# Last stage of a graph-attention kernel rebuilt: 32-wide blocks as row and column tiles of TensorE, third layer with held weights

## The diff under test

Layer 2 now runs five full products and, in place of the eight mostly empty ones, four with 32 rows of weights (each from the partitions of its combination, into its own bank) and four with 32 columns (each into its own 32 partitions of bank 4). Layer 3 holds `w3` (widened to 32 columns) and streams the 512 nodes of `h2` past it, four combinations into four 32-partition strips of one bank; a ScalarE copy and four small products against a 0/1 matrix `fold` sum the strips into the node-major form of before. GpSimd now adds x (it did the residual sum); ScalarE makes `y` (112 columns of it) and the result by scale and bias; the mean and variance part is spread over rounds. All loops are unrolled, x has four buffers and the result four. The small weights are loaded, and `w1` prepared, during the first stage.

```diff
@@ finish: buffers
-        x = sb("x_in", [P, 2, C, D])
-        y = sb("y", [P, 2, C, D])
-        res = sb("res", [P, 2, C, D])
+        x = sb("x_in", [P, X, C, D])             # X, A, R, F = 4, 2, 4, 3; HEAD = 112
+        y = sb("y", [P, 2, C, HEAD])
+        res = sb("res", [P, R, C, D])
-        layer = banks[1:7]
+        layer = banks[0:5]
@@ gpsimd
-                    nc.gpsimd.tensor_tensor(res[:, s, 0:k, :], x[:, s, 0:k, :], y[:, s, 0:k, :], ALU.add
-                                            ).then_inc(d["res"], 1)
+                    for j in range(k):
+                        pool.wait_ge(d["scaled"], tiles(c) + j + 1)
+                        row = x[:, c % X, j, :].rearrange("p (a w) -> p a w", a=2)
+                        nc.gpsimd.tensor_tensor(row, row, row_halves(agg[:, c % A, j, :]), ALU.add).then_inc(d["x1"], 1)
@@ scalar
+                        nc.scalar.activation(y[:, c % 2, j, :], x[:, c % X, j, 0:HEAD], ACT.Identity,
+                                             bias=offset[:, c % 2, j:j + 1], scale=rstd[:, c % 2, j:j + 1]
+                                             ).then_inc(d["y"], 1)
...
+                        nc.scalar.activation(res[:, c % R, j, :], x[:, c % X, j, :], ACT.Identity,
+                                             bias=offset[:, c % 2, j:j + 1], scale=more[:, c % 2, j:j + 1]
+                                             ).then_inc(d["res"], 1)
...
+                for c in rounds(2, 1):
+                    if 0 <= c < ALL:
+                        relu1(c, size(c), (0, 1, 2, 3, 4))
+                    stage(c - 1, keep_outs)
+                    stage(c + 1, result)
+                    stage(c + 2, root)
+                    stage(c + 2, normal)
+                    stage(c + 1, features)
+                    stage(c, relu2)
@@ tensor
-                        if g < 4:
-                            pairs = ((g, g), (4 + g, 4))
-                        else:
-                            pairs = tuple((8 + i, i) for i in range(5))
-                        for i, (weights, units) in enumerate(pairs):
-                            last = nc.tensor.matmul(bank[:, 0:w], w2[:, weights, :], h1[:, units, 0:w],
-                                                    start=(i == 0), stop=(i == len(pairs) - 1))
...
-                    for j in tiles:
-                        for g in range(5):
-                            last = nc.tensor.matmul(y3[:, 8 * j:8 * j + 8], h2[:, g, j * P:(j + 1) * P],
-                                                    w3[:, g, :], start=(g == 0), stop=(g == 4))
+                def layer2_wide(c, k):
...
+                    for g in range(4):
+                        pe.wait_ge(d["h1"], 5 * c + g + 1)
+                        nc.tensor.matmul(layer[g][:, 0:w], w2[:, g, :], h1[:, g, 0:w], start=True, stop=False)
+                    pe.wait_ge(d["h1"], 5 * c + 5)
+                    nc.tensor.matmul(layer[4][:, 0:w], w2[:, 12, :], h1[:, 4, 0:w], start=True, stop=False)
...
+                def layer2_tiles(c, k):
+                    w = k * P
+                    for g in range(4):
+                        part = slice(REM * g, REM * (g + 1))
+                        last = nc.tensor.matmul(layer[g][:, 0:w], w2[part, 4 + g, :], h1[part, 4, 0:w], start=False,
+                                                stop=True)
+                    last.then_inc(d["mm2"], 1)
+                    for g in range(4):
+                        part = slice(REM * g, REM * (g + 1))
+                        last = nc.tensor.matmul(layer[4][part, 0:w], w2[:, 8 + g, part], h1[:, g, 0:w], start=False,
+                                                stop=True)
+                    last.then_inc(d["mm2"], 1)
...
+                def layer3_wide(c, k):
...
+                    pe.wait_ge(d["h2"], 5 * (c + 1))
...
+                    for g in range(4):
+                        nc.tensor.matmul(y3[32 * g:32 * (g + 1), 0:w], w3[:, g, :], h2[:, g, 0:w], start=True,
+                                         stop=g > 0)
+                    nc.tensor.matmul(y3[0:32, 0:w], w3[:, 4, :], h2[:, 4, 0:w], start=False, stop=True
+                                     ).then_inc(d["wide"], 1)
...
+                def layer3_fold(c, k):
+                    pe.wait_ge(d["outsT"], c + 1)
+                    for j in range(k):
+                        last = nc.tensor.matmul(y3[:, 8 * j:8 * j + 8], outsT[:, j * P:(j + 1) * P], fold[:, :],
+                                                start=True, stop=True)
...
+                for c in rounds(0, 1):
+                    if c < ALL:
+                        layer1(c, size(c), (0, 1, 2, 3))
+                    stage(c - 1, layer3_wide)
+                    if c < ALL:
+                        layer1(c, size(c), (4,))
+                    stage(c + 1, transpose)
+                    stage(c, layer2_wide)
+                    stage(c - 1, layer3_fold)
+                    stage(c, layer2_tiles)
@@ vector
+                for c in rounds(3, 2):
+                    stage(c + 1, features)
+                    stage(c + 2, measure)
+                    if c < 0:
+                        stage(c + 2, affine)
+                        stage(c + 3, scale)
+                    else:
+                        stage(c + 3, scale)
+                        stage(c + 2, affine)
+                    stage(c - 1, tail)
```

More of the change, by code:

```diff
@@ L65 @@
 CHUNKS = NODE_TILES // CHUNK
+CHOOSE_STEPS = 6
+TAIL_STEPS = 9
 def row_values(rows):
@@ L182, in project @@
         part = sb("part", [P, P])
-        eps = sb("eps", [P, 1])
+        late_slot = keep["gathered"][0:PAIRS, SLOTS - 1, :, :].rearrange("p j w -> p (j w)")
+        w1_raw = late_slot[:, 0:5 * P].rearrange("p (u m) -> p u m", m=P)
+        w1_rest = late_slot[:, 5 * P:10 * P].rearrange("p (u m) -> p u m", m=P)
+        w1_half = late_slot[:, 10 * P:25 * P].bitcast(BF16).rearrange("p (i u m) -> p i u m", i=6, m=P)
+        w1_part = [w1_half[:, i, :, :] for i in range(3)]
+        w1_sum = [w1_half[:, 3 + i, :, :] for i in range(2)]
+        w1_pick = sb("w1_pick", [PAIRS, 3])
+        eps = keep["eps"]
         bias = sb("bias", [P, D])
@@ L222, in project @@
         s_ptab = [sem(f"parts_stored{i}") for i in range(2)]
-        names = "mean wc centre squares std rstd h pre leak row prod esrc edst kept split chain turn reach".split()
+        names = "mean wc centre squares std rstd h pre leak row prod esrc edst kept split chain turn reach w1".split()
         d = {k: sem("pro_" + k) for k in names}
@@ L972, in sem @@
             return top.enter_context(nc.semaphore(name))
[L974 to L987, removed]
-        x = sb("x_in", [P, 2, C, D])
-        agg = sb("agg_in", [P, 2, C, ROW])
-        y = sb("y", [P, 2, C, D])
-        res = sb("res", [P, 2, C, D])
+        C, X, A, R, F = CHUNK, 4, 2, 4, 3
+        HEAD = 112
+        w1, w2, w3, b2, b3 = keep["w1"], keep["w2"], keep["w3"], keep["b2"], keep["b3"]
+        countdown, digits, eps, fold = keep["countdown"], keep["digits"], keep["eps"], keep["fold"]
+        x = sb("x_in", [P, X, C, D])
+        agg = sb("agg_in", [P, A, C, ROW])
+        y = sb("y", [P, 2, C, HEAD])
+        res = sb("res", [P, R, C, D])
         wsum = sb("wsum", [P, C, HEADS])
-        rsum = sb("rsum", [P, C, HEADS])
         stats = sb("fstats", [P, C, 6])
[L995 to L998, removed]
+        mean_var = sb("fmean_var", [P, 2, C, 2])
+        std = sb("fstd", [P, 2, C])
+        rstd = sb("frstd", [P, 2, C])
+        more = sb("more", [P, 2, C])
+        offset = sb("offset", [P, 2, C])
         hits = sb("hits", [P, C, 64])
@@ L1030, in finish @@
[L1030 to L1053, removed]
+        s_ones, s_i16 = sem("feats_ones_set"), sem("fin_ident16_set")
@@ new lines, in finish, with size @@
+        s_x = [sem(f"chunk_x_loaded{i}") for i in range(X)]
+        s_agg = [sem(f"chunk_agg_loaded{i}") for i in range(A)]
+        s_out = [sem(f"out_stored{i}") for i in range(R)]
+        names = ("wsum rsum scaled x1 stats mean_var std rstd affine y res ops nibbles best hits flags choose "
+                 "feats_t featsT mm1 h1 mm2 h2 wide outsT y3 tail hot placed").split()
+        d = {k: sem("fin_" + k) for k in names}
+        ALL = CHUNKS + 1
+        def size(c):
+            return C if c < CHUNKS else NODE_TILES - CHUNKS * C
@@ L1055, in finish, with tiles, rounds, stage @@
+        def tiles(c):
+            return min(c * C, NODE_TILES)
+        def rounds(lead, drain):
+            return range(-lead, ALL + drain)
+        def stage(c, do):
+            if 0 <= c < ALL:
+                do(c, size(c))
         with nc.Block() as block:
@@ L1057, in _ @@
             def _(sp):
[L1058 to L1070, removed]
@@ L1072, in store, with load_x @@
-                def store(c, s, k):
-                    wait_alone(sp, d["placed"], c * C + k, s_sp_on)
-                    wait_alone(sp, d["carried"], c + 1, s_sp_on)
+                def load_x(c, k):
```

(180 more changed lines are left out.)

279 lines of the change are left out of this document (139 added, 140 removed).

## The computation

```python
x = x + gnn(layernorm(x), edge_attr_8, src, dst, W, b, w_att_src, w_att_dst)     # 6250 x 512
x = x + ffn(layernorm(x)[None], Wa, ba, Ws, bs)[0]

def ffn(x, Wa, ba, Ws, bs):
    x_ge = zeros(..., 8, 160)                       # positions 0 and 1 carry a nibble of each operand
    x_ge[..., 0, NIB_A] = decode_nibble(x, 16); x_ge[..., 1, NIB_A] = decode_nibble(x, 32)
    x_ge[..., 0, NIB_B] = decode_nibble(x, 48); x_ge[..., 1, NIB_B] = decode_nibble(x, 64)
    x_ge[..., :, 35] = x[..., 105]; x_ge[..., :, 36] = x[..., 106]
    # three linear layers of 160 x 160, relu after the first two
    y = where(m_add, pipeline(x_ge, Wa, ba), where(m_sub, pipeline(x_ge, Ws, bs), x_ge))
    out = x                                         # plus 2 * one_hot(clip(round(y[..., 0, 100]))) at 128:144,
    return out                                      # the same of position 1 at 144:160, and a carry at 160
```

## The kernel as it stood

| | |
|---|---|
| median of 3 runs | 1723.26 us (1714.57 to 1725.73) |
| profiled execution, its own time / span | 1733.08 us / 1731.3 us |
| TensorE, VectorE, ScalarE, GpSimd busy, of the span | 83%, 66%, 22%, 55% |
| of 50 us from 1550 to 1600 us (last stage): TensorE, VectorE, ScalarE, GpSimd busy | 50.00, 40.38, 16.78, 17.13 us |
| granted TensorE clock, 1450-1500, 1500-1550, 1550-1600, 1600-1650, 1650-1700 us | 0.72, 0.80, 0.90, 0.90, 0.86 |

### Its profile

The page is one execution under the profiler, slowest core; times in us unless marked ns, Lnnn a source line. Parts: engine busy times, 40 slices in busy tenths (PEclk is TensorE's granted clock), DMA queues, the critical chain, the costliest instruction groups (busy, mean ns, idle before and its releaser), DMA issues. The chain is left out here.

```text
span 1731.3 us, 21643 instructions
## 1 busy us (share of the span) xinstructions
PE 1436.4 (83%) x6496; PEld 955.4 (55%) x6496; DVE 1141.7 (66%) x2698; ACT 388.6 (22%) x890; POOL 950.6 (55%) x980
## 2 busy tenths in 40 slices
PE   8999308897888898888888888888888882999997
PEld 3444106565665665666666656666656660455555
DVE  4898518666676665666675757566656638778882
ACT  6676202111111111111111111111111101223331
POOL 3676765665665666666666666666666601223341
PEclk9999758898998998999999989998999995779896
DMA  6877565676776776777677767777776714344431
GB/s 234 273 230 220 169 185 161 199 206 197 206 211 190 212 204 198 204 199 213 199 202 205 206 199 210 200 210 201 207 205 201 202 48 166 110 148 158 162 118 54
DMA packets 146144, 325.66 MB, mean 188 GB/s; under 512 B 41320, under 2 KB 41576, under 8 KB 146036
## 3 DMA queue, kind: packets, MB, share of 16 engines
q0 software_dynamic: 62720, 208.78, 43.3%
q1 hardware_dynamic: 83316, 115.59, 19.8%
HBM read 268.05 MB, written 56.24 MB: 187 GB/s over the span
## 5 line engine op out<-in xcount | busy, mean ns | idle before, releaser
L164 POOL DMA_INDIRECT gathered<-table_h,k_src x784 | 743.6, 948 | 443.2 <-issue 209.4
L906 PE MATMUL bank<-gathered,member 128*128 128x260 f32 x3136 | 810.8, 411 | 81.4 <-issue 78.2
L906 PEld LDWEIGHTS bank<-gathered,member 128*128 128x128 f32 x3136 | 624.3, 203 | 280.3 <-issue 166.2
L869 DVE TENSOR_TENSOR gathered<-gathered,bank 128x512 f32<-128x512 f32 x784 | 478.4, 679 | 3.8
L938 ACT ACTIVATE summed<-bank 128x520 f32<-128x520 f32 x112 | 67.6, 604 | 954.7 <-PE bank L906 770.9
L832 DVE TENSOR_REDUCE at_dst<-bank 128x56 f32<-128x168 f32 x112 | 36.8, 328 | 252.4 <-remote 250.2
L825 DVE TENSOR_TENSOR member<-bank,k_rel 128x896 f32<-128x896 f32 x112 | 121.5, 1087 | 108.0 <-PE bank L906 84.2
L1121 POOL TENSOR_TENSOR res<-x_in,y 128x2048 f32<-128x2048 f32 (+1 forms) x13 | 62.4, 4801 | 235.9 <-DMA out<-res 157.6
L1204 PE MATMUL bank<-h,w 128*128 128x512 f32 (+1 forms) x338 | 176.9, 672 | 0.0
L469 PE MATMUL bank<-wc,xT 128*128 128x512 f32 x392 | 169.7, 594 | 6.7 <-DMA xT<-in_xT 5.9
L890 PE MATMUL bank<-w_ident,member 128*128 128x128 bf16 x784 | 74.1, 227 | 108.9 <-issue 49.0
(11 more groups left out here) (125 smaller groups left out, 885.2 us busy)
## 6 DMA issues: line engine op xcount, KB each, us to landing
table_agg<-summed SPq DMA_DIRECT2D x112, 260.0 KB
table_h<-hrow SPq DMA_DIRECT2D x49, 260.0 KB, 2.3
xt<-in_x SPq DMA_DIRECT2D x49, 256.0 KB, 4.0
xT<-in_xT SPq DMA_DIRECT2D x49, 256.0 KB, 4.1
gathered<-table_h,k_src POOLq DMA_INDIRECT x784
agg_in<-table_agg SPq DMA_DIRECT2D x12, 1040.0 KB, 7.6
x_in<-in_x SPq DMA_DIRECT2D x12, 1024.0 KB, 5.5
out<-res SPq DMA_DIRECT2D x12, 1024.0 KB, 4.3
```

The costliest lines, as they stand in the source:

```text
L164: pool.indirect_dma_start(out=keep["gathered"][:, g % SLOTS, j, :], out_offset=None, in_=t["h"][:, :], in_offset=bass.IndirectOffsetOnAxis ...
L869: nc.vector.tensor_tensor(values, values, by_half(coef[:, j * HEADS:(j + 1) * HEADS]).unsqueeze(3) .to_broadcast([P, 2, HEADS // 2, HD]), ...
L906: last = nc.tensor.matmul(sums_of(g)[:, a, :], member[:, g % M, j, :], gathered[:, g % S, j, a * HALF:(a + 1) * HALF], start=start, stop=stop)
```

## On the chip

New time over old: 0.9535, so faster.

The kernel after takes 1643.71 us (median of 10, 1634.43 to 1650.98) against 1725.92 us before on the same chips: ratio 0.9535, 95% interval 0.9506 to 0.9565, about 82 us less. The profiled execution has a span of 1636.8 us. The forecast was 1674 us with a range from 1646 us; the direction was right, and the gain of 82 us was 1.7 times the 49 us that were forecast.

The account below looks back on a forecast made before the run. TensorE was taken to bound the last stage: 11 chunks at about 17 us in place of 20.2 give 35 us, the head 19, less up to 5 for w1 work, about 49 us in sum: 1674 us, range 1646 to 1706.

Parts of the forecast that it names:

- TensorE bounds the stage: Last stage: TensorE runs without a gap, 17.53 us from one layer 1 to the next at full clock.
- Five record times for four tiles: Layer 2 and layer 3 tiles: neighbours overlap only in part, 2.3 us for four; layer 2's rows and columns 4.6 us.
- complete overlap: Tiles in the last stage: if they overlapped completely, the kernel would take 1650 us.
- A clock factor of 1.15: Last stage: 20.2 us a chunk before was 1.15 times full-clock time; the same factor makes 14.8 us about 17.
- The waits around layer 3 hide only partly: Last stage: waits for all of h2, 3.2 us of ScalarE a chunk, fall beside column tiles and layer 1.
- VectorE stays below TensorE: Last stage: VectorE loses the x sum and y, and at about 13 us a chunk stays below TensorE's about 17.
- The head: 19 us less, given back up to 5: Start of last stage: second chunk's layer 1 at 1466, not 1485 us; w1 work in the first stage costs up to 5.
- The strongest way to end slower: Last stage: no tile overlap, 18.8 us of TensorE, low clock, 25 us a chunk, kernel about 1755 us; slower 0.04.

## Review

### Why the prediction was right in direction and too small in size

**The cause of the result.** The 82 us (ratio 0.9535) come mainly from a chunk of the last stage that fell from 20.2 to 12.9 us, 11 times: 80 of the 95 us by which the two traces differ. Two changes did that, and the rebuilt third layer is the decisive one. With the same rebuilt stage, all four combinations were measured (a chunk from the middle of the stage; for the kernel after, the mean of 11):

| second layer | third layer | ratio to before | chunk us | clock, 1550 to 1600 us |
|---|---|---|---|---|
| 13 full products | h2 as weights, 8 columns | 1.001 | 20.8 | 0.78 |
| 5 full and tiles | h2 as weights, 8 columns | 1.000 | 20.5 | 0.69 |
| 13 full products | w3 held, 512 columns | 0.965 | 15.7 | 1.00 |
| 5 full and tiles | w3 held, 512 columns (after) | 0.9535 | 12.9 | 0.93 |

Held weights alone gain 64 us. Tiles gain 20 us by the ratios (31 us by the medians, of different chips, and by the traces) beside the held weights, and nothing without them; put into the kernel before by themselves they made it 1.2% slower. Both rows with 8 columns lose at the clock: TensorE was never idle in the first, yet its granted clock was 0.58 in the 7.2 us behind the third layer. With only the columns raised from 8 to 128, zeros, its chunk went from 20.8 to 17.6 us. That is 3.1 of the 5.1 us that the held weights save there, and it is the clock (net of the 0.3 us that the wider stream costs); the other 2 are less work in the third layer.

**That TensorE bounds the stage, 17.53 us a chunk at full clock: right.** With only the other parts of the change (work moved off VectorE, more buffers, unrolled loops, weights loaded early) the kernel took 1738.61 us, ratio 1.001, with TensorE busy 50.00 of 50 us.

**Five record times for four tiles: wrong, and one of the two terms that were mis-sized.** The prediction took it that the two records of one float32 tile follow each other, so that only neighbouring tiles overlap in part: 2.3 us for four. The trace has four records running together and then the other four: 1.07 to 1.11 us, against 3.63 for eight full records, 3.3 to 3.4 times. Layer 2's tiles cost 2.2 us and not 4.6, the four strips of layer 3 1.07 and not 2.3, so TensorE's work in a chunk is 10.9 us, not 14.8. With every tile placed between products of other shapes the kernel took 1775.75 us (ratio 1.022), and a lone tile 0.97 to 1.05 us; a full product took 1.06 us between tiles and 0.86 to 0.91 among its like. The Trainium skill, "TensorEngine Tiling (Array Packing)", section Tiling Modes (Key Properties), has independent tiles load and multiply in parallel, and a change of tiling mode drain TensorE. The four records at once agree with the first; the longer products between other shapes would fit the second, but no run separates a drain from other costs. The Trainium skill, "TensorE: Matmul & The Clock Gate", section Measured speedup vs the span model, gives 3.07 for four row tiles of 512 columns. 3.3 was measured here.

The prediction priced complete overlap, which is what happened, at 1650 us, near the 1643.71 measured. That nearness is partly luck: by its own terms, with two record times (0.9 us) for four tiles, the chunk would be 10.6 x 1.15 = 12.2 us and the kernel about 1621 us, or 1630 with VectorE's 13 us as the bound.

**A clock factor of 1.15, carried over from before: wrong, the other mis-sized term.** It belonged to the work that the change removes. The old third layer loads 128x128 weights 20 times a chunk and streams 8 columns past each; behind it the granted clock went to the 1.2 GHz level (0.59 for 6.6 us of a chunk in the kernel before). With 128 zero-padded columns in place of 8, the same loads in the same order, the third layer took 4.66 us, the clock stayed at 2.4 GHz and the kernel came 1.9% faster. In the kernel after, the mean chunk is 12.9 us and one at full clock 12.1, a factor of 1.07. It is not the clock alone: three chunks at a clock of 0.88 to 0.89 take 13.75 to 14.31 us, and VectorE's rounds of 13.0 us add the rest. The low clock did not go away altogether, and what brings it back in those three was not tested.

**The waits around layer 3 hide only partly: right, but the sum gave them nothing.** TensorE's 10.9 us of work, the sum of its groups, stand in a chunk of 12.1, so about 1.2 us are wait for h2 (the trace counts TensorE busy 11.39 us there, as single products between waits take longer). 10.9 in place of 14.8 us of work, 1.2 us of wait, and 1.07 in place of 1.15 turn the predicted 17 us into 12.9.

**VectorE stays below TensorE: only nearly right.** In part of the stage after, from about 1500 to 1540 us, it sets the pace: it is busy 38.97 of 40 us, and one of its rounds takes 13.0 us (1513.42 to 1526.39), as the prediction's "about 13" has it. What fell below it was TensorE, with 12.1 us a chunk. With the x sum and y left on it, at 15.4 us busy a chunk as before, VectorE would by this estimate have been the bound throughout; that was not tried. ScalarE, forecast at about 11 us, is at 11.0 of 12.1 us, so less TensorE work alone would gain little more.

**The head: 19 us less, given back up to 5: somewhat too much.** The kernel before issued other loads, most of them of weights, for 4 us first, and its first table load took 10.20 us; now VectorE starts 5.3 us behind that load. But the stage also begins 4.8 us later (its first load of any kind at 1430.40, before at 1425.62; how much of that is the work moved into the first stage was not measured), and layer 1 of the second chunk comes at 1474.3 us in place of 1485.2: 11 us net where 14 were forecast.

**The strongest way to end slower, no overlap and a low clock.** It did not happen to this kernel, but the experiments met both halves of it: tiles out of order (1775.75 us) and the old third layer put back (1735.21 us, ratio 1.000) each took the gain away.

### What to carry to other kernels

Count a small-operand product not only by its time but by what it does to TensorE's clock: where many products stream only a few columns past each block of weights, swap the operands so that the wide one streams, or stream more columns if that costs little (0.3 us of 4.35 here), and look at the granted clock of the stretch behind it. Tiles pay only side by side with tiles of the same shape; group them, and look afterwards for the wait that the shorter stretch no longer hides. Don't carry a clock factor read from before over to a change that alters what TensorE does.

### What the runs showed of the hardware that was not expected

- TensorE, busy without a gap by the trace, was granted 0.58 of its clock behind 40 float32 records of 8 columns, and 1.00 behind 40 of 128 columns (6.12 and 3.63 us for the same eight full records).
- 40 records with 128x128 weights took 4.35 us with 8 columns each at full clock (kernel before), 8.02 us at the lower clock, and 4.66 us with 128 columns at full clock: sixteen times the stream cost 0.3 us.
- The two records of a tile that stood alone took 0.97 to 1.05 us, a full product between tiles 1.06, one among full products 0.86 to 0.91.
- In float32 the records of four tiles ran four at a time, eight in 1.07 to 1.11 us; eight full ones took 3.63 us.
